# Block rows of a mixture of experts turned by VectorE instead of TensorE, and the last shared block moved behind the routed ones

## The chip, the cores and the metric

One core of one Trainium2 chip runs the whole program. The metric is the device time of one execution in microseconds. Float32 in and out; matmuls run on pairs of fp32r tiles, a high part and the rest (low part), three products for each.

## The reference

2 sequences of 1024 tokens, width 512. First an attention with a bias of its own, then a residual and a layer norm; then a mixture of experts, a residual and a second layer norm:

```python
logits = jnp.einsum('ed,btd->bte', gate_w, x)
scores = jax.nn.sigmoid(logits) + gate_b
weights, indices = jax.lax.top_k(scores, TOP_K)            # 4 of 16 experts
weights = weights / weights.sum(-1, keepdims=True)
shared_out = jax.nn.silu(x @ w1_shared) * (x @ w3_shared) @ w2_shared
...
h3 = jax.nn.silu(h1 * h2)          # h1 = x @ w1_routed[e], h2 = x @ w3_routed[e], 512 x 352
experts_out = jnp.einsum('btec,ecd->bted', h3, w2_routed)  # 352 x 512
routed_out = jnp.einsum('bted,bte->btd', experts_out, router_probs)
x = _layernorm(x + shared_out + routed_out)
```

Only the 4 chosen experts of a token matter, so the kernel computes those alone.

## The kernel before

Each engine runs an instruction list of its own, written out by hand with semaphores between them; an engine that waits holds up all that stands behind in its list. DMAs are issued by SyncE, ScalarE and GpSimd from the same lists.

**Attention** comes first and is not touched; the result x1 (after the first norm) stays in `acc`, 16 tiles of 128 tokens.

**Shared expert and routing.** The shared network runs over 4 groups of 512 tokens (`NBLK`) and 3 chunks of 128 hidden columns (`SHC`; the first has the gate's 16 columns in its padding). A unit (group, chunk) is 12 matmuls with W1 and 12 with W3 (`project`, `first`, `third`, `hidden`), Silu (`shared_silu`), product (`shared_mul`), a split into high and low part (`shared_hi`, `shared_lo`), and 12 matmuls with W2 (`down`). After three downs VectorE copies the group out (`evacuate`) and ScalarE stores it to DRAM (`shared_store`). VectorE meanwhile ranks the tokens by expert (`router_choice`, `dispatch`); GpSimd then scatters each token's row, 512 values with its 4 weights and expert numbers, to `sorted_tokens_dram`: 4 rounds (one for each choice, in the order of experts) of 16 indirect DMAs (line 562).

**Routed blocks.** The sorted rows are worked off in `MAXB` = 79 blocks of 128 rows, each with one expert; a table `tab` says which. The order of TensorE in block b is: 12 matmuls of 352 columns with W1 (`block_up`), 3 transposes of block b-1's hidden rows (`block_h`, line 1710), 12 with W3, 4 transposes of block b+1's rows (`block_x`, line 1695), 9 matmuls of 512 columns with W2 for block b-1 (`block_down`). All matmuls are issued in line 1344. Around it:

- ScalarE: copy of W1's result (line 869), high part of block b-1's hidden rows (878), high part of the turned rows of block b+1 (859), Silu (873), load of block b+5's rows (`load_block`, 854, one DMA of 128 x 520 values), then scaling and store of block b-1's result (`block_store`, 888 and 890).
- VectorE: low part of the hidden rows of block b-1 (954), product (1287), low part of the turned rows (954), the block's weights from its rows (`block_weight`, 1298).
- The turned rows `RXT` lie in one buffer; W3 of block b must be through before block b+1's high part is written. The ring of loaded rows (`xrows`) has 4 places.
- SyncE loads the experts' weights in 11 pieces each, GpSimd splits each piece into high and low part (`split_expert`, lines 515 and 517) into one of 4 places. A place is free when the blocks of the expert in it are done.

**Gathers.** After the last split GpSimd adds the results back to `acc` with 4 rounds of 16 indirect DMAs (line 596). Round k waits until the blocks of all experts up to number 12 + k are stored. The shared results were added by 16 DMAs (line 582) before.

**Second norm.** Statistics on VectorE, scaling on ScalarE and GpSimd (`BY_POOL`), in three groups of tiles (`NORM_GROUPS`), and SyncE stores the tiles (line 461).

## Time and profile before

| | us |
|---|---|
| median of 3 runs | 1087.09 (1086.53 to 1087.29) |
| profiled execution | 1087.01 |
| its span | 1085.1 |
| TensorE busy | 1062.1 (98%) |
| GpSimd busy | 582.4 (54%) |
| VectorE busy | 452.1 (42%) |
| ScalarE busy | 377.4 (35%) |

Busy shares are means over stages with different limits. The chain of work that ended last tells which engine set the end; the timeline of a stretch tells what an engine did and what ended its idle time; a stretch of the windows view gives busy time by engine and the granted clock.

### The profile page before, as it was taken

What the parts mean: (1) busy time and instruction counts of PE and PEld (TensorE: products, weight loads), DVE (VectorE), ACT (ScalarE), POOL (GpSimd) and SP (SyncE); (2) the same over time, 40 slices, a digit from 0 to 9 for tenths busy, and PEclk for the clock granted to TensorE, in tenths of its full rate; (3) what the DMA queues carried; (4) which work ended last, traced back from release to release, by engine and by line L of the source; (5) the groups of instructions that cost most, each with busy time, mean ns of one, the idle gap of its engine ahead of it and who ended that gap; (6) DMA issues with size and microseconds to landing.
All of it is one profiled execution on the core that took longest, in us unless ns stands there. A gap on an engine that the chain in (4) does not pass through costs nothing.

```text
span 1085.1 us, 17583 instructions
## 1 busy us (share of the span) xinstructions
PE 1062.1 (98%) x5719; PEld 931.3 (86%) x5719; DVE 452.1 (42%) x980; ACT 377.4 (35%) x704; POOL 582.4 (54%) x578
## 2 busy tenths in 40 slices
PE   9999999999999999999999999999999999999993
PEld 7888888888888888788899999999999999999992
DVE  5355443336653345883433333333333332322225
ACT  4234322215333223422233333333333333333334
POOL 4120410013003005467789996999387984888773
PEclk9999999999999999999999999999999999999996
DMA  6210345640007797148886679556455663699987
GB/s 215 87 31 1 100 162 194 221 167 21 1 1 245 245 336 243 33 174 304 295 277 177 184 187 252 178 176 179 127 165 166 179 180 119 169 216 222 218 158 232
DMA packets 90722, 185.42 MB, mean 171 GB/s; under 512 B 12560, under 2 KB 40976, under 8 KB 89488
## 3 DMA queue, kind: packets, MB, share of 16 engines
q10 hardware_dynamic: 26944, 88.22, 23.9%
q1 hardware_dynamic: 46928, 58.06, 18.4%
q0 software_dynamic: 16768, 38.02, 15.6%
q8 instruction: 55, 0.90, 0.3%
q14 instruction: 27, 0.22, 0.1%
HBM read 136.03 MB, written 89.98 MB: 208 GB/s over the span
## 4 chain that ended last, share of the span: by engine, by line
PE 97%; DVE 2%; DMA 0%; ACT 0%; issue 0%; ACTq 0%
PE ps L1344 86%; PE ps L1695 3%; PE ps L1710 2%; PE ps L1350 1%; PE ps L1520 1%; PE ps L1486 1%; DVE bst L1317 1%; DMA acc<-_attn_hidden_states_dram 0%; DVE acc L1002 0%; PE ps L1397 0%; DVE R L954 0%; PE ps L1454 0%; PE ps L1390 0%; DVE rstd L986 0%; DVE rstd L993 0%
## 5 line engine op out<-in xcount | busy, mean ns | idle before, releaser
L1344 PE MATMUL ps<-R 128*128 (+2 forms) x4683 | 1000.5, 368 | 2.2 <-DVE R L954 2.0
L1344 PEld LDWEIGHTS ps<-R 128*128 128x128 f32 (+1 forms) x4683 | 814.4, 188 | 117.1 <-issue 7.0
L954 DVE TENSOR_TENSOR R<-ps,R 128x512 fp32r<-128x512 f32 (+1 forms) x282 | 181.8, 651 | 416.4 <-ACT R L878 252.5
L517 POOL TENSOR_TENSOR R<-raw,R 128x352 fp32r<-128x352 f32 (+2 forms) x165 | 171.3, 1038 | 13.0
L515 POOL TENSOR_TENSOR R<-raw,ones 128x352 fp32r<-128x352 f32 (+2 forms) x165 | 145.2, 880 | 53.0 <-PE ps L1344 36.8
L478 POOL TENSOR_TENSOR R<-raw,ones 128x512 fp32r<-128x512 f32 x27 | 31.1, 1152 | 264.4 <-PE ps L1344 216.3
L596 POOL DMA_INDIRECT acc<-expert_rows_dram,pos x64 | 99.5, 1555 | 19.9 <-issue 18.3
L611 ACT ACTIVATE R<-ps 128x512 fp32r<-128x512 f32 x124 | 70.2, 596 | 92.4 <-PE ps L1520 46.3
L859 ACT ACTIVATE R<-ps 128x512 fp32r<-128x512 f32 x79 | 47.3, 598 | 144.1 <-PE ps L1695 144.1
L888 ACT ACTIVATE scratch<-ps,small 128x512 f32<-128x512 f32 x79 | 54.4, 688 | 100.9 <-PE ps L1344 77.7
L562 POOL DMA_INDIRECT sorted_tokens_dram<-acc,pos x64 | 65.0, 1015 | 41.1 <-DVE pos L1209 22.2
L1287 DVE TENSOR_TENSOR small<-small,ps 128x352 f32<-128x352 f32 x79 | 41.2, 521 | 63.8 <-PE ps L1344 63.8
L869 ACT ACTIVATE small<-ps 128x352 f32<-128x352 f32 x79 | 36.7, 465 | 88.3 <-PE ps L1344 87.8
L978 DVE TENSOR_REDUCE stat<-ps 128x1 f32<-128x1024 f32 x32 | 39.0, 1220 | 40.5 <-PE ps L1344 40.4
L724 ACT ACTIVATE scratch<-ps,stat 128x1024 f32<-128x1024 f32 x16 | 17.9, 1117 | 90.0 <-DVE stat L980 90.0
L1695 PE MATMUL ps<-ident,R 128*128 128x128 f32 x316 | 47.3, 272 | 0.0
L1695 PEld LDWEIGHTS ps<-ident,R 128*128 128x128 f32 x316 | 39.3, 140 | 1.8
L956 DVE SCALAR_TENSOR_TENSOR R<-ps,bcol,R 128x512 fp32r<-128x512 f32 x32 | 24.0, 749 | 39.7 <-ACT R L613 39.7
L873 ACT ACTIVATE small<-small 128x352 f32<-128x352 f32 x79 | 38.7, 490 | 2.0 <-DVE small L1287 2.0
L878 ACT ACTIVATE R<-ps 128x384 fp32r<-128x384 f32 x79 | 38.4, 486 | 1.4 <-PE ps L1710 1.4
L1710 PE MATMUL ps<-ident,small 128*128 128x128 f32 x237 | 38.7, 272 | 0.0
L613 ACT ACTIVATE R<-ps,bcol 128x512 fp32r<-128x512 f32 x32 | 21.9, 685 | 46.7 <-PE ps L1344 46.7
(150 smaller groups left out, 516.4 us busy)
## 6 DMA issues: line engine op xcount, KB each, us to landing
raw<-in_L_ffn_w_routed_dram SPq DMA_DIRECT2D x128, 176.0 KB, 2.6
R<-sorted_tokens_dram ACTq DMA_DIRECT2D x79, 260.0 KB, 3.3
sorted_tokens_dram<-_attn_hidden_states_dram ACTq DMA_DIRECT2D x5, 4095.0 KB, 14.8
expert_rows_dram<-scratch ACTq DMA_DIRECT2D x79, 256.0 KB, 3.9
raw<-in_L_ffn_w_routed_dram SPq DMA_DIRECT2D x32, 256.0 KB, 3.0
acc<-_attn_hidden_states_dram SPq DMA_DIRECT2D x23, 256.0 KB, 4.5
raw<-in_L_attn_c_attn_w_dram SPq DMA_DIRECT2D x17, 256.0 KB, 5.6
acc<-shared_rows_dram POOLq DMA_DIRECT2D x16, 256.0 KB, 14.7
```

The costliest lines, as they stand in the source:

```text
L515: nc.gpsimd.tensor_tensor(hi, src, ones[0:rows, :].to_broadcast([rows, width]), ALU.mult).then_inc(fw_hi, 1)
L517: nc.gpsimd.tensor_tensor(lo, src, hi.bitcast(f32), ALU.subtract).then_inc(fw_lo, 1)
L562: nc.gpsimd.indirect_dma_start(out=xs_dram, out_offset=bass.IndirectOffsetOnAxis(ap=at, axis=0), in_=rows[:, t, :], in_offset=None).then_i ...
L596: nc.gpsimd.indirect_dma_start(out=acc[:, t, :], out_offset=None, in_=ys_dram, in_offset=rows_at, compute_op=ALU.add).then_inc(g_ld[t], 16)
L611: nc.scalar.activation(dst, src, ACT.Copy).then_inc(done, 1)
L859: nc.scalar.activation(RXT[:, 0], tiled(bank(2)), ACT.Copy).then_inc(xr_hi, 1)
L888: nc.scalar.activation(yring[b % 4], bank(4 + 3 * (b % 2)), ACT.Copy, scale=block_w[:, b:b + 1]).then_inc(y_cp, 1)
L954: nc.vector.tensor_tensor(dst, src, hi.bitcast(f32), ALU.subtract).then_inc(done, 1)
L1287: nc.vector.tensor_tensor(z[b % 2][:, 0:HID], z[b % 2][:, 0:HID], bank(1 + 5 * (b % 2))[:, 0:HID], ALU.mult).then_inc(z_mul, 1)
L1344: ins = nc.tensor.matmul(dst, lhs(a), rhs(b_), start=first and i == 0, stop=last and i == 2)
L1695: ins = nc.tensor.transpose(bank(2)[:, k * P:(k + 1) * P], xrows[b % 4][:, k * P:(k + 1) * P], ident[:, :])
L1710: ins = nc.tensor.transpose(bank(3)[:, c * P:(c + 1) * P], z[b % 2][:, c * P:(c + 1) * P], ident[:, :])
```

## The change

The rows of a block are loaded in four DMAs of 32 rows, each row as 4 pieces of 512 bytes that go to four groups of 32 partitions (`spread`). VectorE then turns 32x32 squares from there to PSUM (`block_turn`), which gives the turned rows in an order of features that W1 and W3 are loaded in as well. TensorE's four transposes per block are gone. VectorE turns block b+2 in its iteration b. The rows' weights and expert numbers, part of the row load before, come by a DMA of their own for 8 blocks (`load_weights`). Block 1's turned rows have a buffer of their own (`RXT1`).

The last group of 512 tokens no longer goes through the shared stage (but for the W1 part that has the gate's columns). Its x1 is stored to DRAM, the shared weights are loaded and split as a seventeenth expert, and its 4 tiles are blocks 79 to 82, behind the routed ones; their results are added to `acc` from PSUM (`late_add`). Silu comes before the product there. Statistics of the second norm are placed between these last blocks, in four groups of tiles, and the gathers take the last 4 tiles first in each round.

Core of the diff:

```diff
-    SHU = SHC * NBLK
+    NBS = NBLK - 1
+    SHD = SHC * NBS
+    EARLY_T = NBS * (SEQ // NBB) // P
+    LATE = TILES - EARLY_T
...
+    NBT = MAXB + LATE
...
-        HB = [view(at, 2, BLK) for at in (34816, 24576)]
+        HB = [view(at, 2, BLK) for at in (24576, 34816)]
...
+        RXT1 = view(WSZ, 2, KD, P)
+
+        def rxt(b):
+            return RXT1 if b == 1 else RXT
...
-        STAGED = [0, 4, 5, 0, 1, 4, 5, 0, 0, 1, 2, 4, 0, 1, 2, 3]
+        STAGED = [3, 4, 5, 0, 1, 4, 5, 3, 0, 1, 2, 3]
...
+        def w_ext(b):
+
+            at = 2 * TOPK * (b % (4 * EARLY))
+            return crow[:, at:at + TOPK], crow[:, at + TOPK:at + 2 * TOPK]
+
+        def spread(ap):
+
+            return ap.rearrange("i (q d) -> q i d", q=4)
...
-        UNITS = [(nb, 0) for nb in range(NBLK)] + [(nb, c) for nb in range(NBLK) for c in range(1, SHC)]
+        UNITS = [(nb, 0) for nb in range(NBLK)] + [(nb, c) for nb in range(NBS) for c in range(1, SHC)]
...
+        H_ORDER = [u for u in range(len(UNITS)) if u != NBS]
...
-        E0_AT = {2: [0], 3: [1], 4: [2], 5: [3], 6: [4], 7: [5], 8: [6, 7], 9: [8], 10: [9, 10]}
-
-
-        NORM_GROUPS = [(0, 6), (6, 11), (11, 16)]
-        BY_POOL = [3, 4, 5, 9, 10, 13, 15]
+        E0_AT = {2: [0], 3: [1, 2], 4: [3, 4], 5: [5, 6], 6: [7, 8], 7: [9, 10]}
+
+
+        NORM_GROUPS = [(0, 8), (8, 14), (14, 15), (15, 16)]
+        BY_POOL = [0, 1, 2, 3, 4, 8, 9, 10]
...
-            for e in range(NE):
+            for e in range(NE + 1):
                 for i in range(PIECES):
                     n = SHP + PIECES * e + i
                     sp.wait_ge(fw_lo, n - 2)
                     if i < 2 * KD:
                         kind, k = divmod(i, KD)
-                        rows = (w1_routed, w3_routed)[kind][e, k * P:(k + 1) * P, :]
+                        src = (w1_routed, w3_routed)[kind][e] if e < NE else (w1_shared, w3_shared)[kind]
+                        rows = src.rearrange("(q k j) h -> k q j h", q=4, k=KD)[k]
                         sp.dma_start(raw[:, n % 3, 0:HID], rows).then_inc(wraw_ld[n % 3], 16)
                     else:
                         k = i - 2 * KD
                         m = LAST_ROWS if k == HC - 1 else P
-                        sp.dma_start(raw[0:m, n % 3, :], w2_routed[e, k * P:k * P + m, :]).then_inc(wraw_ld[n % 3], 16)
-
-            for t in (0, 1, 3, 2, 4, 5, 6, 7, 9, 8, 10, 11, 12, 13, 14, 15):
+                        src = w2_routed[e] if e < NE else w2_shared
+                        sp.dma_start(raw[0:m, n % 3, :], src[k * P:k * P + m, :]).then_inc(wraw_ld[n % 3], 16)
+
+            for t in (0, 5, 1, 6, 2, 7, 3, 4, 8, 11, 9, 12, 10, 13, 14, 15):
...
-            for e in range(1, NE):
+            for e in range(1, NE + 1):
                 if e == 1:
-                    pool.wait_ge(h_mm, SHU)
+                    pool.wait_ge(h_mm, SHD)
                     pool.wait_ge(fw_lo, SHP + PIECES)
                 elif e < NWS:
-                    pool.wait_ge(o_mm, SHU)
+                    pool.wait_ge(o_mm, SHD)
+                    pool.wait_ge(u3_mm, 2)
                 else:
                     freed = pool.value_load(tab[0:1, MAXB + 1 + e - NWS:MAXB + 2 + e - NWS], min_val=1, max_val=MAXB + 1)
                     pool.wait_ge(blk_done, freed)
...
-                for t in range(TILES):
+                for t in list(range(EARLY_T, TILES)) + list(range(EARLY_T)):
                     n = TOPK * t + k
                     rows_at = bass.IndirectOffsetOnAxis(ap=pos[:, n:n + 1], axis=0)
-                    pool.wait_ge(g_ld[t], 16 * (k + 1))
+                    if k or t < EARLY_T:
+                        pool.wait_ge(g_ld[t], added(t) - 16 * (TOPK - k))
                     nc.gpsimd.indirect_dma_start(out=acc[:, t, :], out_offset=None, in_=ys_dram, in_offset=rows_at,
                                                  compute_op=ALU.add).then_inc(g_ld[t], 16)
...
-            shared_silu(3)
+            act.wait_ge(x1_ok, 2 * TB - TB // 2)
+            act.wait_ge(x1a_ok, TB // 2)
+            for j in range(LATE):
+                act.dma_start(x1_dram[j * P:(j + 1) * P, :], acc[:, EARLY_T + j, :]).then_inc(x1_st, 16)
...
-            shared_store(1)
-            shared_silu(9)
+
+            def load_weights(b):
+
+                n = min(EARLY, MAXB - b)
+                if b == 0:
+                    act.wait_ge(sh_st[5], 16 * STAGED.count(5))
+                elif b >= 4 * EARLY:
+                    act.wait_ge(w_ok, b - 3 * EARLY)
+                at = 2 * TOPK * (b % (4 * EARLY))
+                act.dma_start(crow[:, at:at + 2 * TOPK * n].rearrange("p (b c) -> p b c", b=n),
+                              xs_dram[b * P:(b + n) * P, D:ROW].rearrange("(b p) c -> p b c", p=P)).then_inc(w_ld, 16)
 
             def load_block(b):
                 if b == 0:
                     act.wait_ge(tab_ok, 1)
                     act.wait_ge(sc_st[0], 16 * TILES + 16)
-                if b == 1:
-                    act.wait_ge(sc_st[1], 16 * TILES + 16)
-                elif b == 2:
+                elif b == 1:
 
                     for k, needed in enumerate(landed):
                         act.wait_ge(sc_st[k + 1], needed)
                         nc.scalar.activation(gate[:, k:k + 1], ones[:, :], ACT.Copy).then_inc(warm_ok, 1)
                 elif b == EARLY:
-                    for k in range(2, TOPK):
+                    for k in range(1, TOPK):
                         act.wait_ge(sc_st[k], 16 * TILES + 16)
                 if b >= 4:
-                    act.wait_ge(w_ok, b - 3)
-                    act.wait_ge(xr_ps, b - 3)
-                act.dma_start(xrows[b % 4], xs_dram[b * P:(b + 1) * P, :]).then_inc(xs_ld[b % 4], 16)
+                    act.wait_ge(xr_tr, b - 3)
+                if b < MAXB and b % EARLY == 0 and b:
+                    load_weights(b)
+                if b < MAXB:
+                    for a in range(4):
+                        act.dma_start(xrows[b % 4][:, a * P:(a + 1) * P],
+                                      spread(xs_dram[b * P + 32 * a:b * P + 32 * (a + 1), 0:D])).then_inc(xs_ld[b % 4], 16)
+                    if b == 1:
+                        load_weights(0)
+                else:
+                    j = b - MAXB
+                    act.wait_ge(x1_st, 16 * LATE)
+                    for a in range(4):
+                        act.dma_start(xrows[b % 4][:, a * P:(a + 1) * P],
+                                      spread(x1_dram[j * P + 32 * a:j * P + 32 * (a + 1), :])).then_inc(xs_ld[b % 4], 16)
 
             def block_x_hi(b):
-                act.wait_ge(xr_ps, b + 1)
-                act.wait_ge(*((u3_mm, b) if b else (o_mm, SHU - 1)))
-                nc.scalar.activation(RXT[:, 0], tiled(bank(2)), ACT.Copy).then_inc(xr_hi, 1)
+                act.wait_ge(xr_tr, b + 1)
+                if b != 1:
+                    act.wait_ge(*((u3_mm, b) if b else (o_mm, SHD - 1)))
+                nc.scalar.activation(rxt(b)[:, 0], tiled(bank(2)), ACT.Copy).then_inc(xr_hi, 1)
...
-            shared_hi(8)
-            shared_hi(9)
+            shared_silu(8)
+            shared_hi(7)
             load_block(0)
             landed = [act.value_load(tab[0:1, SC_AT + k:SC_AT + k + 1], min_val=16, max_val=16 * TILES + 16)
                       for k in range(TOPK - 1)]
-            shared_silu(10)
-            shared_hi(10)
-            shared_store(2)
+            shared_store(1)
             load_block(1)
-            shared_silu(11)
-            shared_hi(11)
+            shared_silu(9)
+            shared_hi(8)
             block_x_hi(0)
-            act.wait_ge(ys_init, 16 * (TOPK + 1))
-            for b in range(MAXB + 1):
-                if b < MAXB:
+            block_x_hi(1)
+            act.wait_ge(rows_init, 16 * (INIT_COPIES + TOPK + 1))
...
+            for b in range(NBT + 1):
+                if b < NBT:
                     block_h1(b)
                 if b:
                     block_h_hi(b - 1)
-                if b + 1 < MAXB:
+                if 0 < b < NBT - 1:
                     block_x_hi(b + 1)
                 if b < MAXB:
                     block_silu(b)
                 if b == 0:
                     load_block(2)
-                    shared_store(NBLK - 1)
+                    shared_store(NBS - 1)
                 elif b == 1:
                     for n in range(3, 7):
                         load_block(n)
-                elif b < MAXB - 5:
+                elif b == 2:
+                    load_block(7)
+                elif b == 6:
+                    for n in range(EARLY, 12):
+                        load_block(n)
+                elif 6 < b < NBT - 5:
                     load_block(b + 5)
-                if b and b != MAXB - 1:
-                    if b == MAXB:
-                        block_store(b - 2)
-                        nc.scalar.activation(warm[:, :], ones[:, :], ACT.Sqrt).then_inc(warm_ok, 1)
+                if 0 < b <= MAXB:
                     block_store(b - 1)
...
+            def block_turn(b):
+
+                dve.wait_ge(xs_ld[b % 4], 64 * (b // 4 + 1))
+                dve.wait_ge(*((xr_lo, b) if b else (h3_ok, SHD - 1)))
+                nc.vector.transpose(bank(2).rearrange("p (k a i) -> p a k i", k=KD, a=4),
+                                    xrows[b % 4][:, 0:D].rearrange("p (a k j) -> p a k j", a=4, k=KD)).then_inc(xr_tr, 1)
+
             def block_weight(b):
 
-                dve.wait_ge(xs_ld[b % 4], 16 * (b // 4 + 1))
+                dve.wait_ge(w_ld, 16 * (b // EARLY + 1))
                 if b:
                     dve.wait_ge(w_ok, b)
-                nc.vector.scalar_tensor_tensor(picked, xrows[b % 4][:, D + TOPK:ROW], block_e[:, b:b + 1], xrows[b % 4][:, D:D + TOPK],
+                ws, ids = w_ext(b)
+                nc.vector.scalar_tensor_tensor(picked, ids, block_e[:, b:b + 1], ws,
                                                ALU.is_equal, ALU.mult, accum_out=block_w[:, b:b + 1]).then_inc(w_ok, 1)
...
+            def late_add(j):
+
+                b, t = MAXB + j, EARLY_T + j
+                dve.wait_ge(blk_done, b + 2)
+                dve.wait_ge(g_ld[t], added(t))
+                nc.vector.tensor_tensor(acc[:, t, :], bank(4 + 3 * (b % 2)), acc[:, t, :], ALU.add).then_inc(late_ok, 1)
...
+            block_turn(0)
+            block_x_lo(0)
+            block_turn(1)
+            evacuate(NBS - 1)
+            block_x_lo(1)
+            block_weight(0)
+            for b in range(NBT + 1):
+                if b > MAXB + 1:
+                    late_add(b - MAXB - 2)
+                if b:
+                    block_h_lo(b - 1)
+                if b < NBT:
+                    block_mul(b)
+                if 0 < b < NBT - 1:
+                    block_x_lo(b + 1)
+                if b < NBT - 2:
+                    block_turn(b + 2)
+                if b + 1 < MAXB:
+                    block_weight(b + 1)
+
+                if b == MAXB:
+                    out_stats(0, 4)
+                elif b == MAXB + 1:
+                    out_stats(4, 8)
+                    out_variance(0)
+                elif b == MAXB + 2:
+                    out_factors(0)
+                    out_stats(8, 12)
+                elif b == MAXB + 3:
+                    out_stats(12, 14)
+                    out_variance(1)
             out_factors(1)
-            out_stats(13, 16)
-            norm_variance(slice(11, 16), TILES + 16)
+            out_stats(14, 15)
+            out_variance(2)
+            late_add(LATE - 1)
             out_factors(2)
+            out_stats(15, 16)
+            out_variance(3)
+            out_factors(3)
...
                 for s in range(TPB):
+                    if d == 0 and s == 3:
+                        pe.wait_ge(pos_ok, 1)
                     ins = product(bank(4 + s), lambda i: HB[d % 2][:, i, s * P:(s + 1) * P], lambda i: SW2[c][:, i, :],
...
-            pe.wait_ge(h3_ok, 1)
-            third(3, ranks_at(1))
             pe.wait_ge(fw_lo, 8)
-            pe.wait_ge(h1_cp, 5)
-            hidden(5)
+            pe.wait_ge(h1_cp, 3)
+            hidden(5, ranks_at(1))
             pe.wait_ge(fw_lo, 9)
             pe.wait_ge(h3_ok, 3)
-            pe.wait_ge(pos_ok, 1)
             down(0)
...
-            hidden(10)
-            down(8)
-            hidden(11)
-            down(9)
-            down(10)
-
...
-            def block_x(b):
-
-                pe.wait_ge(xs_ld[b % 4], 16 * (b // 4 + 1))
-                for k in range(KD):
-                    ins = nc.tensor.transpose(bank(2)[:, k * P:(k + 1) * P], xrows[b % 4][:, k * P:(k + 1) * P], ident[:, :])
-                ins.then_inc(xr_ps, 1)
-
...
-            block_x(0)
-            down(11)
+            down(SHD - 1)
             before = None
-            for b in range(MAXB + 1):
+            for b in range(NBT + 1):
                 if b == 1:
-                    pe.wait_ge(ev_ok, TILES)
-                if b < MAXB:
-                    e = pe.value_load(tab[0:1, b:b + 1], min_val=0, max_val=NE - 1)
+                    pe.wait_ge(ev_ok, EARLY_T)
+                if b < NBT:
+                    e = pe.value_load(tab[0:1, b:b + 1], min_val=0, max_val=NE - 1) if b < MAXB else NE
                     pe.wait_ge(xr_lo, b + 1)
                     block_up(b, e, W1_AT, 5 * (b % 2), KD, u1_mm)
                 if b:
                     block_h(b - 1)
-                if b == MAXB:
+                if b == NBT:
                     idle_turns(10)
-                if b < MAXB:
+                if b < NBT:
                     block_up(b, e, W3_AT, 1 + 5 * (b % 2), 2 * KD, u3_mm)
-                if b + 1 < MAXB:
-                    block_x(b + 1)
                 if b:
                     block_down(b - 1, before)
                 before = e
```

## Rows read from the trace of the kernel before

**Rows 1.** The page: busy times, and the chain by engine.

```profile
PE 1062.1 (98%) x5719; PEld 931.3 (86%) x5719; DVE 452.1 (42%) x980; ACT 377.4 (35%) x704; POOL 582.4 (54%) x578
...
PE 97%; DVE 2%; DMA 0%; ACT 0%; issue 0%; ACTq 0%
```

**Rows 2.** Groups by line (busy us, mean ns), and the chain by line.

```profile
L1695 PE MATMUL ps<-ident,R 128*128 128x128 f32 x316 | 47.3, 272 | 0.0
...
PE ps L1344 86%; PE ps L1695 3%; PE ps L1710 2%; PE ps L1350 1%; PE ps L1520 1%; PE ps L1486 1%; DVE bst L1317 1%; DMA acc<-_attn_hidden_states_dram 0%; DVE acc L1002 0%; PE ps L1397 0%; DVE R L954 0%; PE ps L1454 0%; PE ps L1390 0%; DVE rstd L986 0%; DVE rstd L993 0%
```

**Rows 3.** Timeline of one late block: start us, us, engine, line, operation.

```profile
1047.14 0.60 PE L1695 MATMUL ps<-ident,R 128*128 128x128 f32 x4
...
1047.49 4.26 PE L1344 MATMUL ps<-R 128*128 x21
...
1048.41 0.69 DVE L954 TENSOR_TENSOR R<-ps,R 128x512 fp32r<-128x512 f32 x1 [0.54 <-ACT R L859]
...
1051.80 0.46 ACT L869 ACTIVATE small<-ps 128x352 f32<-128x352 f32 x1 [1.24 <-PE ps L1344]
...
1052.67 0.56 DVE L954 TENSOR_TENSOR R<-ps,R 128x384 fp32r<-128x384 f32 x1 [3.44 <-ACT R L878]
...
1053.84 0.60 PE L1695 MATMUL ps<-ident,R 128*128 128x128 f32 x4
```

**Rows 4.** Timeline of the end of the shared stage, TensorE.

```profile
477.83 53.01 PE L1344 MATMUL ps<-R 128*128 128x512 f32 x233
...
531.03 6.86 PE L1344 MATMUL ps<-R 128*128 128x512 f32 x36
```

**Rows 5.** Timeline: TensorE's wait ahead of block 1, a burst of loads.

```profile
540.12 2.18 PE L1344 MATMUL ps<-R 128*128 x12 [1.79 <-DVE R L954]
...
545.56 1.72 ACTq L854 DMA_DIRECT2D R<-sorted_tokens_dram  x3
...
547.41 0.69 ACT L888 ACTIVATE scratch<-ps,small 128x512 f32<-128x512 f32 x1 [1.41 <-PE ps L1344]
```

**Rows 6.** DMA issues: count, KB each, median us from issue to landing.

```profile
R<-sorted_tokens_dram ACTq DMA_DIRECT2D x79, 260.0 KB, 3.3
...
raw<-in_L_attn_c_attn_w_dram SPq DMA_DIRECT2D x17, 256.0 KB, 5.6
...
shared_rows_dram<-scratch ACTq DMA_DIRECT2D x11, 256.0 KB, 4.2
```

**Rows 7.** Timeline of DMA issues in a row, ScalarE then SyncE.

```profile
538.49 0.33 ACTq L854 DMA_DIRECT2D R<-sorted_tokens_dram  x1
...
538.86 0.44 ACTq L782 DMA_DIRECT2D shared_rows_dram<-scratch  x1
...
539.34 0.47 ACTq L782 DMA_DIRECT2D shared_rows_dram<-scratch  x1
...
2.67 1.80 SPq L393 DMA_DIRECT2D raw<-in_L_attn_c_attn_w_dram  x1
```

**Rows 8.** Waits of GpSimd (total us, times, longest); landing of the gathers.

```profile
POOL R L515 <- PE ps L1344: 36.8, 4, 18.0
...
DMA to landing us min/median/max: 4.8/7.2/9.1
```

**Rows 9.** Timeline of GpSimd: last split, first gather, last round, last gather.

```profile
915.87 0.77 POOL L515 TENSOR_TENSOR R<-raw,ones 128x352 fp32r<-128x352 f32 x1 [13.72 <-PE ps L1344]
...
937.09 0.19 POOL L590 TENSOR_TENSOR lw<-ones 128x1 f32<-128x1 f32 x1
...
1033.71 0.19 POOL L590 TENSOR_TENSOR lw<-ones 128x1 f32<-128x1 f32 x1 [6.44 <-DMA expert_rows_dram<-scratch]
...
1062.28 1.55 POOL L596 DMA_INDIRECT acc<-expert_rows_dram,pos  x1 [0.31 <-issue]
```

**Rows 10.** Stretches: us by engine (PE, PEld, DVE, ACT, POOL), clock, DMA share, GB/s.

```profile
533.80:1056.10 522.30, 520.51 (x3109) 482.27 (x3108) 169.61 (x393) 194.97 (x390) 426.91 (x425) 1.00 0.71 187
...
1066.90:1085.00 18.10, 0.00 (x0) 0.00 (x0) 9.69 (x37) 7.97 (x13) 5.30 (x7) 0.55 0.70 259
```

130 lines of the change are left out of this document (59 added, 71 removed).

## The prediction

> **What bounds the kernel now.** Read the busy shares and the chain of the page first [rows 1]: TensorE is busy for 98% of the span and 97% of the chain that ended last is its own, at a granted clock of 1.00, the 2.4 GHz level [rows 10]. So time goes only where matmul time, TensorE idle time or the tail after the last matmul goes. Next the groups of TensorE by form [rows 2]: the 316 transposes of block rows. Their mean of 272 ns each is pipelined and is not what they cost; that is read from the timeline of one block [rows 3]. There, the four transposes begin at 1047.14 and the next matmul at 1047.49: 0.35 us. The whole block repeats every 6.70 us (transposes at 1047.14 and 1053.84), and no engine but TensorE is late: VectorE ends its half of the hidden rows at 1053.23, 0.6 us before TensorE is through with W3. Last the tail [rows 10]: from the end of the last matmul, 1066.9, to the span's end 18.1 us pass without TensorE.
>
> **Transposes out, VectorE in.** 79 blocks by 0.35 us is 27.7 us; the period becomes 6.35 us. The upper end is the chain's 3.2% of that line [rows 2], 34.7 us; the lower end is nothing, if the turn from W3 to W2 matmuls has a cost that the transposes hid. I take 0.35, since the last W3 matmul before the transposes starts only one matmul pitch ahead of them. The new VectorE turn has no row. Nearest are VectorE's other 128x512 operations, 0.69 us [rows 3]; four times that, 2.8 us, is my upper bound. Per block, VectorE is free from the end of the low part of the rows, 1049.10 (earlier by some 0.35 in the new kernel), to 1052.67, where the hidden rows come, less 0.3 for the block weight: over 3 us. Either bound is hidden in the steady state. I take 0.7. The high copy now waits for W3, not for transposes, and keeps its distance to W1: high copy and low part end about 1.5 us after W3, W2 takes 1.95, so 0.4 us of slack stands.
>
> A rule of the Trainium skill speaks against this part: its page "VectorE: DVE Perf Modes", rules for kernel authors, advises TensorE for a 128x128 transpose whose destination is PSUM, which is the case here. By the row, TensorE gets 27.7 us back; by the rule nothing is won, which is rival (d).
>
> **Four row loads for one.** Each block's rows come in 4 transfers of 32 rows in 512-byte pieces, not in one. One issue took 0.33 us alone; back to back it takes 0.44 to 0.47, with starts 0.48 apart [rows 7] (in another burst three took 1.72, which is 0.57 each [rows 5]). Four are then about 1.8 us of ScalarE's queue, 1.5 more than now. Behind them in order stand the store of the block before, then the copy of the next hidden rows. The first issue goes out beside Silu, about 0.75 us after W3 ends, so the four end 2.6 after it, the store (0.69 and its 0.33 issue) at 3.9, and the copy of hidden rows is due at 4.3. Hidden, with 0.4 here and 0.6 behind it [rows 3]. From a mean of about 0.7 us per issue on (2.8 in all, which uses up both) it would show in every block. Landing: 3.3 us for the 260 KB load now, 5.6 us for a 256 KB load of attention weights, also in 512-byte pieces [rows 6]. Loads run four blocks ahead (25 us), so it hides in the steady state.
>
> **The last shared block moved.** The last 512 tokens' shared network, less the first chunk of W1 that carries router logits, leaves the front: 12 matmuls of W3, 48 of two hidden units, 36 of three downs: 96. 233 of them take 53.01 us [rows 4], 0.2275 each: 21.8 us. Behind the routed blocks come 4 blocks of 128 tokens as a seventeenth expert: 4 x 6.35 = 25.4 us. TensorE so gains 27.7 and loses 3.6. VectorE's evacuations, 4 stores and 4 accumulating loads go with it; GpSimd gains one expert to split, 21.2 us (915.87 to 937.09, [rows 9]), ahead of the gathers.
>
> **Start of the block loop.** Now the rows' matmuls begin at 533.75 (12 matmuls of the last down from 531.03), so 533.75 - 21.8 - 0.36 is 511.5. But the load of block weights waits in ScalarE's queue for the store of a shared tile that used the same memory. That tile is evacuated some 5 us after the down before, its store lands 4.2 us later [rows 6], and the Silu and high copy of the last shared unit stand behind that wait. My walk through the queues gives 1.7 us of TensorE idle, W1 of block 0 at 513.2 and of block 1 at 517.2. That takes the place of the 1.79 us wait there now [rows 5].
>
> Then three bursts. **Block 2:** its load is issued behind Silu of block 0 as now, but the turn stands one block earlier in VectorE's order than the transposes did in TensorE's, and the low part of block 0's hidden rows is queued behind the turn. Issues to 519.8, landed 522.2, turn and weight to 523.3, low part 523.9, due 521.4: 2.5 us of idle. **Blocks 3 to 6:** 16 issues by 0.47 are 7.5 us in one piece of ScalarE's queue; behind them stand a store and the hidden rows' copies: 4.4 us of idle. **Blocks 8 to 11,** the same with one more load: 5.3 us. If these issues all find cover, the 12.2 us vanish; if the queue fills as it did once at the start (1.80 us for one issue [rows 7]), they double.
>
> **Sum for TensorE.** W1 of block 1 at 517.2; 82 periods of 6.35 are 520.7; 12.2 idle: 1050.1. The last block's hidden rows and down add 3.6: 1053.7. Then add, statistics, factors, scaling and store of one tile, about 8.1: three VectorE or ScalarE operations of 0.69 [rows 3, 5], six short ones of 0.2, a store of 3.3 like other 256 KB transfers [rows 6], 1.5 to the end. Span 1062.
>
> **Sum for GpSimd.** The gathers can't move as far. Routing the given inputs through the reference gives 73 blocks in use; experts 11, 12 and 15 end at blocks 56, 58 and 73, the first 8 blocks are expert 0's. Expert 15's split starts when block 55 is done, 915.87 now [rows 9]; its 13.7 us wait is one of four for TensorE, 36.8 in all [rows 8]. In the new kernel that is 517.2 + 55 x 6.35 + 12.2 + 6.5 = 885, GpSimd being free at about 872 by its own work. Two splits of 21.3 give 928; 64 gathers at a spacing of 1.86 [rows 9] with four short starts of 0.7 are 121.8: 1050. The third to fourth round's 6.4 us wait for stored rows [rows 9] falls away. The last gather, started at 1048.4, lands 7.2 us later [rows 8]: 1055.6. VectorE, in its order, waits for the gathers of tiles 0 to 3, 4 to 7, 8 to 11 inside blocks 79 to 81, ahead of work that TensorE needs: TensorE stands about 7 us there, and two blocks' ends follow the last landing: 1055.6 + 1.4 (statistics, low part) + 2.0 (down) + 3.9 (last hidden rows, down) + 8.1 is 1071. This is the later sum and rules. With 1.9 us outside the span (1087.01 against 1085.1, the median 1087.09 being the same within 0.1) it is 1073.
>
> **Rivals.** (a) The bursts find cover. Both sums fall by 12: 1061. For it: only some of what is queued behind them is urgent; against: [rows 5] shows the store waiting for its burst. (b) Clock: idle pieces of 4 to 7 us are longer than any in the loop now (1.8 at most), and over the 18.1 us after the last matmul the granted clock was 0.55 on average [rows 10]. Two or three stretches of some 4 us at the 1.2 GHz level cost half of each: 1080. (c) Slower: four issues per block don't fit. It decides from 0.7 us per issue; at 0.9 us four take 3.6, 0.8 more than the cover, in each of 75 blocks: 60 us on top, 1133. Against: 0.33 to 0.57 in every burst of this queue but one. (d) The change doesn't do what it says: the matmuls stay 6.70 us apart per block. Then 28 us come back on TensorE's sum: 1062 + 27.7 + 1.9 = 1092. By the skill's advice on 128x128 transposes this is where it would end; the measured gap of 0.35 us speaks against it.
>
> **How the numbers follow.** Forecast 0.45; (a) 0.24; (b) 0.16; (c) 0.07; (d) 0.04; rest 0.04. A measurement tells 0.2% (2.2 us) from no change. Forecast, (a) and most of (b) are faster: 0.85; 0.04 the same; 0.11 slower. Range 1056 to 1087.
>
> **What would show it.** Rows: W3 to W2 of a block with nothing between and a period near 6.35; a VectorE turn near 0.7 us; ScalarE issue bursts at blocks 1 and 6 with TensorE idle 4 to 5 us behind them; 2 to 3 us in front of the down of block 0; GpSimd's last gather near 1050, VectorE waiting for it, and a tail after the last matmul near 9. Wrong if the period is above 6.5, if GpSimd is done before 1040, or if TensorE's idle time in the loop is under 5 or over 30 us.

## The result and the profile after

| | before | after |
|---|---|---|
| median of 4 runs, us | 1086.81 (1086.28 to 1087.29) | 1287.05 (1285.88 to 1288.15) |
| span of the profiled execution | 1085.1 | 1285.0 |
| TensorE busy / idle in the span | 1062.1 / 23.0 | 1088.2 / 196.8 |
| mean granted clock of TensorE | 0.992 | 0.928 |

The ratio is 1.184, with a 95% interval of 1.182 to 1.186: slower by 200 us, where 14 us less were forecast. The page of the kernel after: busy time, DMA packets, the chain that ended last, the groups that answer to [rows 1, 2, 8], and two of the DMA issues [rows 6].

```profile
PE 1088.2 (85%) x5451; PEld 938.3 (73%) x5451; DVE 500.9 (39%) x1072; ACT 383.4 (30%) x711; POOL 603.0 (47%) x597
DMA packets 132661, 187.59 MB, mean 146 GB/s; under 512 B 21376, under 2 KB 93056, under 8 KB 131424
ACTq 18%; DMA 16%; PE 14%; DVE 5%; ACT 5%; POOL 4%; issue 3%; DVEq 0%; POOLq 0%
L1427 PE MATMUL ps<-R 128*128 (+3 forms) x4719 | 1043.0, 378 | 188.0 <-DVE R L1009 178.0
L542 POOL TENSOR_TENSOR R<-raw,ones 128x352 fp32r<-128x352 f32 (+2 forms) x176 | 148.8, 846 | 196.3 <-DMA raw<-in_L_ffn_w_routed_dram 141.3
L937 ACT ACTIVATE scratch<-ps,small 128x512 f32<-128x512 f32 x79 | 54.3, 688 | 341.0 <-issue 259.9
L1346 DVE STREAM_TRANSPOSE ps<-R 128x512 f32<-128x512 f32 x83 | 60.3, 727 | 35.0 <-DMA R<-sorted_tokens_dram 26.4
R<-sorted_tokens_dram ACTq DMA_DIRECT2D x316, 64.0 KB
expert_rows_dram<-scratch ACTq DMA_DIRECT2D x79, 256.0 KB, 6.3
```

TensorE held 97% of the chain before; now DMA issues on ScalarE (ACTq, 18%) and DMAs (16%) stand ahead of it. TensorE idles 178.0 us for VectorE's low parts, these wait for ScalarE's high parts, and ScalarE is late because of 259.9 us that its list spent on issues ahead of the scaling in `block_store` (line 937). Apart from that, GpSimd waits 141.3 us for the experts' weights. The store of a block lands after 6.3 us instead of 3.9, though nothing of it was changed.

Next the lines of one burst, in ScalarE's timeline (start, length, engine, line), and what TensorE did meanwhile; then the duration of the row loads' issues over the whole kernel.

```profile
547.64 24.41 ACTq L894 DMA_DIRECT2D R<-sorted_tokens_dram  x16
572.17 0.69 ACT L937 ACTIVATE scratch<-ps,small 128x512 f32<-128x512 f32 x1 [24.05 <-issue]
575.27 2.45 ACTq L894 DMA_DIRECT2D R<-sorted_tokens_dram  x4
```

```profile
575.03 5.94 PE L1427 MATMUL ps<-R 128*128 x21 [19.31 <-DVE R L1009]
580.81 0.49 PE L1781 MATMUL ps<-ident,small 128*128 128x128 f32 x3
...
587.08 0.49 PE L1781 MATMUL ps<-ident,small 128*128 128x128 f32 x3
```

```profile
L894 ACTq DMA_DIRECT2D R<-sorted_tokens_dram x316: 522/586/7396, 503.7 to 1196.2; - x158
```

The 16 issues for blocks 3 to 6 took 24.4 us, 1.5 each, and TensorE stood 19.3 us behind them. The least of the 316 issues took 0.52 us, the middle one 0.59, the longest 7.4. Where the queue is empty the new order does what it was forecast to do: from 580.81 to 587.08 a block takes 6.27 us, with one turn of 0.73 us in it. About a third of the blocks go like that: over the 82 periods between the transposes of one block and the next the middle value is 7.5 us, the longest 31.6 (from 606 to 638 us).

### The profile page after: what moved, and what is told of

Same layout as the page of the kernel before. It is cut to its first block, busy times and chain, and to the rows that moved or that the text cites. A ratio compares the mean times of both kernels' runs of the same rounds, so it can differ in the third digit from the quotient of the medians.

```text
span 1285.0 us, 17480 instructions
## 1 busy us (share of the span) xinstructions
PE 1088.2 (85%) x5451; PEld 938.3 (73%) x5451; DVE 500.9 (39%) x1072; ACT 383.4 (30%) x711; POOL 603.0 (47%) x597
## 2 busy tenths in 40 slices
DMA packets 132661, 187.59 MB, mean 146 GB/s; under 512 B 21376, under 2 KB 93056, under 8 KB 131424
## 4 chain that ended last, share of the span: by engine, by line
ACTq 18%; DMA 16%; PE 14%; DVE 5%; ACT 5%; POOL 4%; issue 3%; DVEq 0%; POOLq 0%
PE ps L1427 14%; ACTq L894 12%; DMA raw<-in_L_ffn_w_routed_dram 12%; ACTq L939 3%; POOL R L544 2%; POOL R L542 2%; DMA raw<-in_L_ffn_w_shared_dram 2%; ACT scratch L937 2%; DMA R<-sorted_tokens_dram 2%; ACT R L927 1%; ACTq L902 1%; DVE R L1009 1%; DVE small L1336 1%; ACT small L922 1%; DMA shared_rows_dram<-crow 1%
## 5 line engine op out<-in xcount | busy, mean ns | idle before, releaser
L1427 PE MATMUL ps<-R 128*128 (+3 forms) x4719 | 1043.0, 378 | 188.0 <-DVE R L1009 178.0
L1427 PEld LDWEIGHTS ps<-R 128*128 128x128 f32 (+1 forms) x4719 | 855.2, 196 | 323.9 <-issue 206.8
L1009 DVE TENSOR_TENSOR R<-ps,R 128x512 fp32r<-128x512 f32 (+1 forms) x290 | 186.5, 649 | 572.8 <-ACT R L927 446.6
L542 POOL TENSOR_TENSOR R<-raw,ones 128x352 fp32r<-128x352 f32 (+2 forms) x176 | 148.8, 846 | 196.3 <-DMA raw<-in_L_ffn_w_routed_dram 141.3
L544 POOL TENSOR_TENSOR R<-raw,R 128x352 fp32r<-128x352 f32 (+2 forms) x176 | 181.7, 1032 | 13.8
L937 ACT ACTIVATE scratch<-ps,small 128x512 f32<-128x512 f32 x79 | 54.3, 688 | 341.0 <-issue 259.9
L625 POOL DMA_INDIRECT acc<-expert_rows_dram,pos x64 | 99.5, 1555 | 20.3 <-issue 19.3
L640 ACT ACTIVATE R<-ps 128x512 fp32r<-128x512 f32 x124 | 70.3, 596 | 92.4 <-PE ps L1603 46.3
L1346 DVE STREAM_TRANSPOSE ps<-R 128x512 f32<-128x512 f32 x83 | 60.3, 727 | 35.0 <-DMA R<-sorted_tokens_dram 26.4
L909 ACT ACTIVATE R<-ps 128x512 fp32r<-128x512 f32 x83 | 49.9, 601 | 49.3 <-PE ps L1427 42.4
L922 ACT ACTIVATE small<-small 128x352 f32<-128x352 f32 x79 | 39.4, 499 | 26.3 <-DVE small L1336 26.2
L507 POOL TENSOR_TENSOR R<-raw,R 128x512 fp32r<-128x512 f32 x27 | 37.7, 1397 | 2.1
```

Source lines behind the costliest of these rows:

```text
L542: nc.gpsimd.tensor_tensor(hi, src, ones[0:rows, :].to_broadcast([rows, width]), ALU.mult).then_inc(fw_hi, 1)
L544: nc.gpsimd.tensor_tensor(lo, src, hi.bitcast(f32), ALU.subtract).then_inc(fw_lo, 1)
L625: nc.gpsimd.indirect_dma_start(out=acc[:, t, :], out_offset=None, in_=ys_dram, in_offset=rows_at, compute_op=ALU.add).then_inc(g_ld[t], 16)
L640: nc.scalar.activation(dst, src, ACT.Copy).then_inc(done, 1)
L937: nc.scalar.activation(yring[b % 4], bank(4 + 3 * (b % 2)), ACT.Copy, scale=block_w[:, b:b + 1]).then_inc(y_cp, 1)
L1009: nc.vector.tensor_tensor(dst, src, hi.bitcast(f32), ALU.subtract).then_inc(done, 1)
```

## The experiments

The diffs below show the core of each edit, with small helpers written out.

**What was to be told apart.** The changed kernel makes three new patterns of DMA: the row loads (32 rows, each in 4 pieces), the W1 and W3 pieces (4 runs of 32 rows of the weight), and the loads of block weights. Theory A: the row loads and the weight pieces have a dimension of 4 outermost (`q` ahead of `i`, `q` ahead of `j`), and such a transfer is carried by four DMA engines only, the same four for both. Theory B: what costs is the number of small pieces and issues, whatever their shape.

**e1: row loads over all engines.** One load takes a column group of all 128 rows into 32 partitions. Bytes, pieces of 512 bytes and number of issues stay; the outermost dimension is 32 instead of 4, and a load fills 32 partitions instead of 128.

```diff
-for a in range(4):
-    act.dma_start(xrows[b % 4][:, a * P:(a + 1) * P], spread(xs_dram[b * P + 32 * a:b * P + 32 * (a + 1), 0:D]))
+for q in range(4):
+    act.dma_start(xrows[b % 4][32 * q:32 * (q + 1), 0:D].rearrange("i (a d) -> i a d", a=4),
+                  xs_dram[b * P:(b + 1) * P, q * P:(q + 1) * P].rearrange("(a i) d -> i a d", a=4))
```

> One edit: the changed kernel's four row loads per block are cut by groups of 32 destination partitions (pattern 32 x 4 x 128 values, 32 outermost) instead of by groups of 32 source rows (4 x 32 x 128, 4 outermost). Same pieces of 512 bytes, same bytes, same count of transfers; the result is the same. Theory A (a transfer whose outermost dimension is 4 is spread over 4 DMA engines only, always the same four, and these are full: row and weight pieces there take 729 us of engine time between 700 and 900 us, 0.91 of four engines): ScalarE's issues fall from a mean of 1.05 us to 0.5 to 0.6, the waits of several us vanish, weight pieces stay slow; 1090 to 1150 us. Theory B (it is the number of 512-byte pieces, 512 per block in place of 128, that fills the queue, wherever they run): no change, 1270 to 1300 us.

Measured: 1157.3 us (1152.7 to 1161.3), 1.066 of before (1.064 to 1.068). Theory A for the rows, with 7 us more than its range: turning their pattern round gives back 130 of the 200 us. The 316 issues take 155 us in all instead of 331, 0.49 us in the mean.

**e2: weight pieces over all engines.** Each W1 or W3 piece comes in four transfers of 32 rows, outermost dimension 32, in place of one. That is more issues, not fewer.

```diff
-rows = src.rearrange("(q k j) h -> k q j h", q=4, k=KD)[k]
-sp.dma_start(raw[:, n % 3, 0:HID], rows)
+for q in range(4):
+    sp.dma_start(raw[32 * q:32 * (q + 1), n % 3, 0:HID], src[q * P + 32 * k:q * P + 32 * (k + 1), :])
```

> One edit to the changed kernel: each W1 and W3 piece is loaded by four transfers of 32 rows (outermost dimension 32) instead of one of 4 x 32 rows (4 outermost). Rows stay as they are. The result is the same. Theory A: half of the load leaves the four engines (354 of 729 us between 700 and 900), row loads find them half free; 1110 to 1180 us. Theory B: weights have nothing to do with it, 1270 to 1300 us, or worse by the added issues.

Measured: 1171.2 us (1168.4 to 1174.7), 1.077 (1.075 to 1.080). Theory A's range: turning the weights' pattern round gives back 116 us.

**e3: both.**

> Both edits together. Theory A: what was forecast for the changed kernel: a period near 6.35 us per block and 1060 to 1085 us. Theory B: 1250 us or more.

Measured: 1093.1 us (1090.0 to 1097.4), 1.0045 (1.003 to 1.006). It is above theory A's range, and far from B's. The page of e3, and the same burst in ScalarE's timeline:

```profile
PE 1049.4 (96%) x5451; PEld 911.1 (83%) x5451; DVE 513.6 (47%) x1072; ACT 382.8 (35%) x711; POOL 601.4 (55%) x597
DMA packets 144808, 187.66 MB, mean 171 GB/s; under 512 B 33520, under 2 KB 105200, under 8 KB 143568
expert_rows_dram<-scratch ACTq DMA_DIRECT2D x79, 256.0 KB, 3.1
```

```profile
530.66 9.25 ACTq L903 DMA_DIRECT2D R<-sorted_tokens_dram  x16
540.03 0.69 ACT L946 ACTIVATE scratch<-ps,small 128x512 f32<-128x512 f32 x1 [8.89 <-issue]
```

The 16 issues take 9.25 us instead of 24.41. Of the 189.4 us between the spans of the kernel after and of e3 (1285.0 and 1095.6), 150.6 are TensorE's idle time (196.8 against 46.2) and 38.8 its busy time with the same matmuls (1088.2 against 1049.4), at a mean clock of 0.928 against 0.98.

The row "under 512 B" counts the engines. It holds the small packets by which a DMA engine posts that its share has landed. Against the kernel after, e1 has 3984 more of them: 332 row loads (83 blocks by 4), 12 each. e2 has 29536 - 21376 = 8160 more: 136 weight pieces had x posts each, now 4 transfers with 16 each, and 136 x (64 - x) = 8160 gives x = 4. e3 has 12144 more, the sum of the two. So a transfer with 4 outermost posts from four engines, with 32 outermost from sixteen. The Trainium skill says so in "DMA: Bandwidth & Descriptors", section "Why a DMA increments its semaphore by 16 and not by 1": for DMAs issued by SyncE or ScalarE the number of engines is the largest up to 16 that divides the slowest dimension of both patterns, on the lowest-numbered ones, and only these post. The packet counts agree on how many engines post; the traces do not name the engine of a packet, so that rows and weights share the same four is what the page states and not shown by a trace. It fits that the two patterns together cost more than their sum: against e3, 194 us together, 64 the weights' alone (e1) and 78 the rows' alone (e2).

What the four engines carried shows in the queues between 700 and 900 us (queue, packets, MB, share of 16 engines' time), first of the kernel after, with the stretch itself (the last three numbers are clock, DMA share and GB/s), then of e3; q10 has rows and stores, q1 the weights.

```profile
700.00:900.00 200.00, 174.11 (x941) 156.03 (x941) 71.07 (x158) 66.09 (x130) 116.18 (x126) 0.97 0.40 130
q10 hardware_dynamic: 20490, 13.65, 21.5%
q1 hardware_dynamic: 8192, 12.18, 17.9%
```

```profile
q1 hardware_dynamic: 16190, 18.32, 36.1%
q10 hardware_dynamic: 26551, 16.49, 30.5%
```

In the kernel after, the 512-byte packets of q10 took 28.3 ns each (13238 of them, 375 us) and the 1408-byte ones of q1 61.6 ns (5760, 355 us). Together that is 729 us of the 800 that four engines have in these 200 us, 91%, while the mean over all sixteen is 40%. The rest of the two queues' time is 532 us (39.4% of 3200, less 729), in transfers that are spread wider; an estimate that gives the four engines a quarter of it comes to 862 of 800 us, so the times of packets overlap in part, and the four engines are as good as full. That is why the page's DMA row looked idle, why issues stood in ScalarE's queue, and why a store spread over sixteen engines landed late.

**e4: the kernel before with the new weight pattern alone.** W1 and W3 in pieces of 4 times 32 rows, as in the change, and nothing else. It leaves the rows' order as it was, so its products are of wrongly ordered weights.

```diff
-rows = (w1_routed, w3_routed)[kind][e, k * P:(k + 1) * P, :]
+rows = (w1_routed, w3_routed)[kind][e].rearrange("(q k j) h -> k q j h", q=4, k=KD)[k]
```

> The kernel before with one edit: W1 and W3 pieces are loaded in the changed kernel's order of rows (4 x 32 rows, 4 outermost) while everything else stays, so the experts' products are of wrongly ordered weights. Theory A: each of these 128 loads runs on 4 engines, 32 packets of 1408 bytes on each: over 2 us of transfer in place of 0.6, landing 1.5 to 2 us later than the 2.6 of before; with a ring of three pieces GpSimd's split of an expert goes from 21 to 26 us or more, of which much is hidden: 1087 to 1110 us. Theory B: 1087 us, GpSimd's splits as before.

Measured: 1124.6 us (1121.9 to 1127.3), 1.034 (1.032 to 1.037), 15 us above theory A's range. Two lines of the kernel before, then the same of e4:

```profile
DMA packets 90722, 185.42 MB, mean 171 GB/s; under 512 B 12560, under 2 KB 40976, under 8 KB 89488
L515 POOL TENSOR_TENSOR R<-raw,ones 128x352 fp32r<-128x352 f32 (+2 forms) x165 | 145.2, 880 | 53.0 <-PE ps L1344 36.8
```

```profile
DMA packets 89185, 185.40 MB, mean 165 GB/s; under 512 B 11024, under 2 KB 39440, under 8 KB 87952
L515 POOL TENSOR_TENSOR R<-raw,ones 128x352 fp32r<-128x352 f32 (+2 forms) x165 | 145.3, 880 | 102.3 <-DMA raw<-in_L_ffn_w_routed_dram 101.4
```

1536 fewer small packets: 128 pieces, 12 each. GpSimd now waits 101.4 us for weights. One line of the diff that the prediction had read over is worth 3.4% by itself in the kernel before.

**e5: e3 with the loads spread out.** What keeps e3 behind the kernel before? TensorE's idle pieces of over 1 us in it: 5.2 at the start, 2.6, 5.9 and 5.9 behind bursts, 6.1 at 667 us, 1.1, then 6.7 and 2.3 at the late blocks.

```diff
+            load_block(2)
+            load_weights(0)
...
-                elif b == 1:
-                    for n in range(3, 7):
-                        load_block(n)
...
+                for n in {0: [3], 1: [4], 2: [5], 3: [6], 4: [7], 5: [], 6: [8, 9], 7: [10, 11],
+                          8: [12, 13]}.get(b, [b + 5] if b < NBT - 5 else []):
+                    load_block(n)
```

> The changed kernel with row loads and W1/W3 pieces in transfers whose outermost dimension has 32 entries, as in e3_both_all_engines (1093.1 us), and with the loads spread out: block 2 and the weights of blocks 0 to 7 are issued before the block loop, then one block an iteration, and blocks 8 to 13 in pairs in iterations 6 to 8, in place of four blocks in iteration 1 and four in iteration 6. Theory P (what is left of the loss is TensorE's idle pieces behind bursts of issues on ScalarE: 2.6 + 5.9 + 5.9 us in e3_both_all_engines): these pieces go and the time falls to 1078 to 1085. Theory G (the end is set by GpSimd, which splits seventeen experts and gathers after the last of them, so that TensorE's idle time comes back at the end as a wait for gathers): the pieces go too, but the time stays within 3 us of 1093, and VectorE's or TensorE's wait for gathers at the late blocks grows by what was saved.

Measured: 1079.9 us (1078.0 to 1082.7), 0.9945 (0.993 to 0.996): theory P's time, 13.2 us off e3, and the first version of the whole change that is faster than the kernel before. But theory G's wait is there too. First the chain of e5 by engine, whose late part runs over GpSimd's gathers; then TensorE and VectorE at the late blocks:

```profile
PE 43%; POOL 30%; DMA 10%; SPq 8%; issue 6%; DVE 1%; POOLq 1%; ACT 0%; ACTq 0%
```

```profile
1045.83 5.88 PE L1428 MATMUL ps<-R 128*128 128x512 f32 x21 [8.37 <-DVE R L1010]
...
1055.79 4.39 PE L1428 MATMUL ps<-R 128*128 128x512 f32 x12 [1.84 <-DVE R L1010]
```

```profile
1039.11 0.69 DVE L1369 BATCH_NORM_STATS2 bst<-acc 128x6 f32<-128x512 f32 x1 [5.64 <-DMA acc<-expert_rows_dram,pos]
...
1045.25 0.53 DVE L1010 TENSOR_TENSOR R<-ps,R 128x384 fp32r<-128x384 f32 x1
```

VectorE waits for gathers in `out_stats(4, 8)` with the low part of the hidden rows queued behind, and TensorE waits for that.

**e6 and e7: the two halves apart.** e6 is the kernel before with VectorE's turn (loads over all engines, spread out much as in e5) and the shared network left in front. e7 is the changed kernel with TensorE's transposes, one row load a block and W1/W3 in their natural order: the late blocks alone.

e6, against the kernel before:

```diff
-                    act.wait_ge(xr_ps, b - 3)
-                act.dma_start(xrows[b % 4], xs_dram[b * P:(b + 1) * P, :]).then_inc(xs_ld[b % 4], 16)
+                    act.wait_ge(xr_tr, b - 3)
+                for q in range(4):
+                    act.dma_start(by_row(xrows[b % 4], q),
+                                  gathered(xs_dram[b * P:(b + 1) * P, q * P:(q + 1) * P])).then_inc(xs_ld[b % 4], 16)
...
-                if b + 1 < MAXB:
-                    block_x(b + 1)
```

e7, against the changed kernel:

```diff
-                if b < NBT - 2:
-                    block_turn(b + 2)
...
+                if b < NBT - 1:
+                    block_x(b + 1)
```

> The kernel before with one half of the change alone: VectorE turns the block rows, the rows and the W1/W3 pieces come in transfers over 32 outermost entries, loads are spread over the iterations; the shared network stays wholly in front and there is no seventeenth expert to split and no late block. Theory G: GpSimd has 21 us less to do than in e3_both_all_engines, TensorE's period of 6.27 us in place of 6.70 decides (79 x 0.43 = 34 us), less some us of idle time at the start: 1055 to 1070, faster than the kernel before. Theory S (VectorE's turn and ScalarE's sixteen more issues a block are worth nothing whatever the engines; the gain of e3 over the changed kernel came only from the shared part): 1085 to 1100.

> The other half alone: the last shared group as blocks 79 to 82 and as a seventeenth expert, with TensorE's four transposes a block, one row load of 128 rows and W1/W3 in their natural order, as in the kernel before. Theory G: TensorE's sum gives 96 x 0.2275 = 21.8 us less in front, 4 x 6.70 = 26.8 us more behind, and GpSimd's seventeenth split of 21 us stands between the last routed expert's weights and the gathers: 1088 to 1105, a loss on its own. Theory L (the late blocks cover the wait for the gathers at the end and pay for themselves): 1070 to 1086.

Measured: e6 1071.2 us (1068.7 to 1073.1), 0.985 (0.983 to 0.987). e7 1083.7 us (1083.2 to 1085.0), 0.997 (0.996 to 0.998), which is theory L's range. e6 lies 1.2 us above theory G's range, far below theory S's. (A block has three issues more there, four for one, not sixteen.) The turn is worth 15.8 us; the late blocks gain 3.2 alone and lose 8.7 on top of the turn (e5 against e6). The halves don't add up.

**e8: e6 with the shared additions spread.** In e6 four blocks around 655 to 680 us took 7.2 to 8.4 us each. ScalarE's issues there:

```profile
661.10 2.01 ACTq L891 DMA_DIRECT2D R<-sorted_tokens_dram  x4
...
668.76 4.77 ACTq L891 DMA_DIRECT2D R<-sorted_tokens_dram  x4
```

```diff
                 if e == NWS:
...
-                    for t in range(TILES):
+                if NWS <= e < NWS + 8:
+                    for t in range(2 * (e - NWS), min(2 * (e - NWS) + 2, TILES)):
                         nc.gpsimd.dma_start(acc[:, t, :], sh_dram[t * P:(t + 1) * P, :], accum_op=ALU.add)
```

> e6_turn_only (1071.2 us) with one thing moved: GpSimd's 16 DMAs that add the shared results to acc, all issued after expert 4's split in e6_turn_only, are issued two after each of the splits of experts 4 to 11. Theory D (the block periods of 8.3, 7.2, 8.4 and 8.4 us in place of 6.27 around 655 to 680 us are row loads and their issues held up behind these 4 MB of additions): these four periods fall to 6.3 to 6.8 us and the time to 1063 to 1067. Theory C (they come from a clock dip or from the weights of that time, whatever these DMAs do): the periods stay and the time too, 1069 to 1073.

Measured: 1067.9 us (1067.4 to 1069.7), 0.983 (0.981 to 0.985). The four periods fell to 6.27 to 6.36, as theory D has it; the time is 0.9 us above its range. VectorE's product of the last block came 4.6 us earlier (1040.7 against 1045.3), and the span of the profiled execution is 4.2 us shorter (1065.5 against 1069.7). The last gather started only 2.2 us earlier (1048.57 against 1050.79), but it doesn't set the end here. The chain of e8:

```profile
PE 94%; DVE 2%; ACTq 2%; ACT 1%; issue 0%; DMA 0%
```

No version found is faster (e10 is equal); it takes 19 us less than the kernel before.

**e9: the seventeenth split cut to 16 columns.** It is e5, and its last four tiles are computed with incomplete weights.

```diff
                     pool.wait_ge(wraw_ld[n % 3], loaded(n))
+                    if e == NE:
+                        hi, lo, width = hi[:, 0:16], lo[:, 0:16], 16
                     src = raw[0:rows, n % 3, 0:width]
```

> e5_both_smoothed (1079.9 us) with the seventeenth expert's split cut to 16 columns of each piece (its blocks then work on what lay there before, so the last four tiles are not the reference's); loads, waits and counts are the same. It takes some 17 us from GpSimd's list. Theory G (GpSimd's list sets the end of the kernel with both halves: split of expert 15, split of the shared weights, 64 gathers): the waits of 8.4 and 1.8 us at the late blocks vanish and the time falls by 8 to 17 us, to 1063 to 1072. Theory P (TensorE's own sum and its idle pieces at the start set it): 1077 to 1081.

Measured: 1083.3 us (1078.5 to 1086.7). It is above both ranges, with runs 8 us apart, and decides nothing between the two theories, as the edit took no time away. GpSimd's timeline in e9:

```profile
926.87 0.22 POOL L553 TENSOR_TENSOR R<-raw,ones 128x16 fp32r<-128x16 f32 x1 [1.49 <-DMA raw<-in_L_ffn_w_shared_dram]
...
930.23 0.21 POOL L553 TENSOR_TENSOR R<-raw,ones 128x16 fp32r<-128x16 f32 x1 [2.84 <-DMA raw<-in_L_ffn_w_shared_dram]
...
937.43 0.22 POOL L553 TENSOR_TENSOR R<-raw,ones 128x16 fp32r<-128x16 f32 x1 [0.56 <-DMA raw<-in_L_ffn_w_shared_dram]
...
940.44 1.65 POOL L636 DMA_INDIRECT acc<-expert_rows_dram,pos  x1 [0.48 <-POOL lw L629]
```

The 11 pieces took from 919.7 to 938.8, with 0.5 us of work in each. The eight W1 and W3 pieces, four transfers each, came 2.1 us apart (919.68 to 934.10), the three of W2, one transfer each, 1.0 us apart: the loads set the pace. The gathers began at 940, in e5 at 935.6.

**e10 and e11: one DMA a piece again.** If the turn reads a partition group's 128 values with a stride of 4, chunk k gets features 4p + k, and a W1/W3 piece is every fourth row of the weight: one DMA, 128 partitions outermost. e10 is e8 with that, e11 is e5 with it.

```diff
-                                    xrows[b % 4][:, 0:D].rearrange("p (a k j) -> p a k j", a=4, k=KD))
+                                    xrows[b % 4][:, 0:D].rearrange("p (a j k) -> p a k j", a=4, k=KD))
...
+                        rows = src.rearrange("(p k) h -> k p h", k=KD)[k]
+                        sp.dma_start(raw[:, n % 3, 0:HID], rows)
```

> e8_turn_adds_spread (1067.9 us) with another order of features: VectorE's turn reads the 128 values of a partition group with a stride of 4 (value 4j+k to chunk k, partition j), so that a W1/W3 piece is rows k, k+4, k+8, ... of the weight: one DMA over 128 partitions with 1408 bytes each, in place of four over 32. SyncE issues 176 - 40 = some 128 W1/W3 transfers instead of 512. Theory W (each piece's four issues of about 0.5 us feed GpSimd's split of 1.7 us a piece too slowly: GpSimd idles 47.8 us ahead of its first pass in e6_turn_only against 15.4 in the kernel before, and its gathers end last): the idle time falls below 25 us, the gathers end some us earlier and the time is 1060 to 1066. Theory N (the end is set by TensorE's blocks, or the strided read makes VectorE's turn longer than the 0.73 us it took): the turn takes over 0.8 us or the time stays at 1067 to 1070.

> e5_both_smoothed (1079.9 us), both halves of the change, with the same stride in the turn and one DMA a W1/W3 piece. Theory W: e9_no_seventeenth_split showed that a split of 16 columns still took 19 us an expert, since the pieces came 1.8 us apart, so the loads and not the splitting set GpSimd's pace; with one DMA a piece GpSimd gets to its gathers earlier, TensorE's waits at the late blocks (8.4 and 1.8 us in e5_both_smoothed) shrink, and the time is 1066 to 1075. Theory N: 1077 to 1082.

Measured: e10 1067.9 us (1066.3 to 1070.1), 0.982 (0.981 to 0.984), the same as e8. e11 1078.1 us (1075.2 to 1079.5), 0.991 (0.989 to 0.993), 1.8 us below e5 with ranges that overlap. Theory N in both. Two groups of e10's page:

```profile
L1334 DVE STREAM_TRANSPOSE ps<-R 128x512 f32<-128x512 f32 x79 | 87.3, 1105 | 8.4 <-DVE R L991 0.5
L537 POOL TENSOR_TENSOR R<-raw,ones 128x352 fp32r<-128x352 f32 (+2 forms) x165 | 143.4, 869 | 42.9 <-PE ps L1395 28.9
```

The turn takes 1.105 us instead of 0.727 with the strided read, and stays hidden. GpSimd waits 13.9 us for weights instead of 37.7 in e8, and 28.9 for TensorE. Its gathers begin 4.5 us earlier than in e8 (926.05 against 930.54), but the fourth round then waits for stored blocks (2.5 us of idle before 1018.0), and the last gather starts at 1046.61, 2.0 us earlier. The time doesn't move: 94% of the chain of e10 are TensorE's too. In e11 the gathers begin no earlier than in e5 (935.97 against 935.56): GpSimd waits 9.8 us for weights instead of 32.0, but 23.5 us for TensorE to be done with the blocks whose place in memory the next weights take.

**e12: no seventeenth expert at all.** e5 with neither loads nor splits of the shared weights; the late blocks use expert 15's, so that the last four tiles are not the reference's.

```diff
-            for e in range(NE + 1):
+            for e in range(NE):
...
-            for e in range(1, NE + 1):
+            for e in range(1, NE):
...
-                    e = pe.value_load(...) if b < MAXB else NE
+                    e = pe.value_load(...) if b < MAXB else NE - 1
```

> e5_both_smoothed (1079.9 us) with the shared weights neither loaded nor split as a seventeenth expert: the late blocks work with the weights of expert 15, so the last four tiles are not the reference's; all else is the same. It takes the whole seventeenth entry, some 20 us, from GpSimd's list and from SyncE's. Theory G (GpSimd's list with splits, fed by SyncE, and 64 gathers sets the end): gathers start some 18 us earlier, the last round then waits for the last routed blocks instead, the waits of 8.4 and 1.8 us at the late blocks go, and the time is 1066 to 1073. Theory P (TensorE's own sum sets it): 1077 to 1081.

Measured: 1069.7 us, two runs at 1066 and two at 1073, all below the lowest of e5 (1078.0); the middle is 10.2 us below e5's. GpSimd's first and last gather in e12:

```profile
917.32 1.65 POOL L634 DMA_INDIRECT acc<-expert_rows_dram,pos  x1 [0.48 <-POOL lw L627]
...
1038.70 1.55 POOL L634 DMA_INDIRECT acc<-expert_rows_dram,pos  x1 [0.30 <-issue]
```

Gathers start 18.2 us earlier, and of TensorE's two waits at the late blocks (10.2 us) one of 1.9 is left. Theory G for the end of e5: it is the seventeenth entry in GpSimd's and SyncE's lists that takes back what the turn gives. How much of it is the loading and how much the splitting stays open, as e9 didn't part them.

## Why the prediction was wrong

- **What bounds the kernel before:** TensorE, as read. No run speaks against it.
- **Transposes out, VectorE in:** right. Forecast 0.35 us a block, measured 0.43 (6.70 to 6.27); forecast turn 0.7, measured 0.73, hidden in every version. The upper bound, the 3.2% of the chain or 34.7 us [rows 2], was the better value: 79 x 0.43 is 34.0. The rule of the Trainium skill that the prediction weighed ("VectorE: DVE Perf Modes", rules for kernel authors) would have left the transposes on TensorE. The trace doesn't agree for this kernel, where TensorE is the bound: it has 0.43 us a block gained, and rival (d) falls.
- **Four row loads for one:** this is the step that failed. It costed the loads by their issues (0.44 to 0.57 us each) and bytes, with a landing from another transfer in 512-byte pieces [rows 6, 7]. It didn't ask over how many engines a pattern with 4 outermost is spread. Measured: 331 us of issues in 316, 1.05 us in the mean, 24.4 us in a burst forecast at 7.5. With the pattern turned round the issues cost about what was forecast: 0.49 and 0.50 us in the mean (e1, e3), and 9.25 us for 16, above the 7.5. TensorE's idle time, 196.8 us in the span, is far over the 30 that the prediction gave as a sign of being wrong.
- **The weights' order** wasn't costed at all. It changes the pattern of 136 transfers in the same way, and is worth 3.4% in the kernel before (e4). Both together fill four engines to 91%, which is why e1 and e2 recover 130 and 116 us alone and 194 together.
- **Start and bursts.** Forecast 1.7, 2.5, 4.4 and 5.3 us of idle; in e3 5.2, 2.6, 5.9 and 5.9. The mechanism was right, the start was mis-sized by 3.5 us: block 1's four issues alone took 3.7 us there (506.86 to 510.58), ahead of the copy that TensorE's work waits for. In the kernel after, the burst of 4.4 cost 19.3. That these bursts were a choice of schedule and not a price of the turn is shown by e5.
- **Sum for GpSimd.** The last gather was forecast to start at 1048.4, with TensorE standing about 7 us in blocks 79 to 81 for VectorE's waits. It started at 1072.2 in e3 and at 1053.5 in e5, where TensorE stood 10.2 us: the mechanism as forecast, 5 us late. e12 shows that this list sets the end of e5. e5, 1079.9 us, is 7 us above the forecast of 1073, with the price of the four engines out of it.
- **The late blocks.** Forecast as a loss of 3.6 us of TensorE's time at a period of 6.35, which the turn would outweigh. e7: alone they gain 3.2 us, as TensorE works while the gathers run: in the profiled executions it is busy 6.7 us longer than before (1068.8) and idle 8.5 us less (14.5 of 1083.3 us). Together with the turn they lose 8.7.
- **Rivals.** (c) had the right sign, and its condition was met, a mean issue of over 0.7 us. Its price at 0.9 us was 1133, and its reason, the cost of an issue, isn't what was at work: e1 has the same number of issues and is 130 us faster. (b) came on top, at more than its price: TensorE was busy 38.8 us longer than in e3 for the same matmuls, at a mean clock of 0.928. (a) fell.

The range of 1056 to 1087 was far too narrow, because the row loads were taken as a cost bounded by their issues and hidden by loading ahead, and the weights' new order as no cost at all. A bound on landing alone doesn't help where engines are full: the loads ran four blocks ahead, and what came late was the queue of issues with the copies behind it, and GpSimd's pieces of weights.

## What to carry to other kernels

Where a change reorders a transfer, write down the outermost dimension of both of its patterns before its bytes: 4 in front of 32 puts the whole transfer on four of sixteen engines, and the mean DMA share of the page (0.40 here) doesn't show it; the count of small packets, and the packets' time against the time of so many engines, do. Issues that were slow to leave a compute engine's queue were here a sign of full DMA engines, not of a costly instruction. And two halves of a change that relieve different engines should be timed apart: here one of them, with its loads mended, gives 1.7% (e8), and the other takes 8.7 us back through the engine that ends last (e5 against e6).

## What the runs showed of the hardware that had not been expected

- Transfers on four crowded engines slowed down others: the stores over sixteen engines landed in 6.3 us instead of 3.1 in e3, their issues had a middle value of 0.645 us instead of 0.344, and one issue of a row load took 7.4 us.
- VectorE's turn of 128x512 values from SBUF to PSUM took 0.727 us, and 1.105 us when it read with a stride of 4 values (e10).
- Sixteen accumulating DMAs of 256 KB from GpSimd, issued at once, made four row-load issues of ScalarE take 4.8 us where 2.0 are usual (e6); two at a time they cost nothing that shows in the block periods (e8).
